# Graph attention with layer norm on eight cores: biases asked for last, the mean of x earlier, the maximum in two halves

## The diff under test

- The loads of the three biases go from the place after the second mask to the end of the load queue. The operations on GpSimd that use them come after the eighth unit of low weights (LATER = 8).
- The mean of x is reduced on VectorE two pairs ahead of the end of the scores. Global key and global value go to another bank of PSUM and no longer wait for the folded maximum.
- The running maximum stays two tiles wide to the end and is kept in two halves; each is turned and reduced by itself, and the two results are joined.
- The global query and the global scores come ahead of the first weighing, not after its second group; ScalarE takes the query ahead of the first exponentials.
- Six more dummy matmuls run in the making of Wlq Wlk^T (BETWEEN = (2, 4)).
- The sums and their splits get a buffer per row tile, in memory that the scores held. ScalarE's fills with the masked value and its scaling of the self values move.

```diff
...
 NG = KT // GT
-FOLD = 10
 SINGLES = 2
 NU = NG + SINGLES
 HIGHS = 6
 TAIL = 6
+LATER = 8
 MT = 8
...
 WARM = 3
-
-
-def top_steps_before(t):
-
-    return FOLD + 3 + t - GT * (FOLD + 1)
+BETWEEN = (2, 4)
...
         q_ps = (across, spread)
-        g_ps = top[:, 1]
+        g_ps = (spread[:], top[:, 1], top[:, 1])
+        turned_top = (across, spread)
         turned_ps = (top[:, 0], across[:])
...
                 mask_in(1)
-                wide(blv[:], blv_in)
-                wide(bgv[:], bgv_in)
-                wide(bev[:], bev_in)
                 sp.dma_start(eye_sb[:], eye).then_inc(eye_loaded, 16)
...
                 sp.dma_start(rows_sb[:, 1], mx_rows).then_inc(rows_loaded, 16)
+                wide(blv[:], blv_in)
+                wide(bgv[:], bgv_in)
+                wide(bev[:], bev_in)
                 for t in range(QT):
...
+                def keep_busy(times):
+
+                    for n in range(times):
+                        nc.tensor.matmul(s_ps[:, 0, 0:D], zeros[:, 0:P], zeros[:], start=True, stop=True)
+
                 pe.wait_ge(zeros_made, 1)
-                for n in range(WARM):
-                    nc.tensor.matmul(s_ps[:, 0, 0:D], zeros[:, 0:P], zeros[:], start=True, stop=True)
+                keep_busy(WARM)
...
                             product.then_inc(mm_made, 1)
+                    keep_busy(BETWEEN[c])
...
-                def turn_top():
-                    pe.wait_ge(eye_loaded, 16)
-                    pe.wait_ge(top_steps, top_steps_before(KT))
+                def turn_top(half):
+                    if half == 0:
+                        pe.wait_ge(eye_loaded, 16)
+                        pe.wait_ge(top_steps, NG)
+                    else:
+                        pe.wait_ge(g_val_taken, 1)
+                        pe.wait_ge(top_steps, NG + 1)
                     for t in range(QT):
                         at = slice(P * t, P * (t + 1))
-                        last = nc.tensor.transpose(across[:, at], last_top[:, at], eye_sb[:])
+                        last = nc.tensor.transpose(turned_top[half][:, at], last_top[:, half, at], eye_sb[:])
                     last.then_inc(top_turned, 1)
...
                     pe.wait_ge(late_loaded, 16)
-                    pe.wait_ge(top_steps, FOLD + 3)
                     for j in range(DC):
                         for c in range(DC):
-                            nc.tensor.matmul(g_ps[:, j:j + 1], wgk[:, c, P * j:P * (j + 1)], x_wide[:, c, 0:1],
+                            nc.tensor.matmul(g_ps[0][:, j:j + 1], wgk[:, c, P * j:P * (j + 1)], x_wide[:, c, 0:1],
                                              start=(c == 0), stop=(c == DC - 1))
                     for c in range(DC):
-                        last = nc.tensor.matmul(g_ps[:, 16:16 + D], x_wide[:, c], wgv[:, c], start=(c == 0), stop=(c == DC - 1))
+                        last = nc.tensor.matmul(g_ps[0][:, 16:16 + D], x_wide[:, c], wgv[:, c], start=(c == 0), stop=(c == DC - 1))
                     last.then_inc(g_made, 1)
                 def global_query():
                     pe.wait_ge(g_taken, 1)
-                    pe.wait_ge(g_val_taken, 1)
+                    pe.wait_ge(top_steps, NG + 1)
                     for j in range(DC):
                         for c in range(DC):
-                            last = nc.tensor.matmul(g_ps[:, j:j + 1], wgq[:, c, P * j:P * (j + 1)], g_key[:, c:c + 1],
+                            last = nc.tensor.matmul(g_ps[1][:, j:j + 1], wgq[:, c, P * j:P * (j + 1)], g_key[:, c:c + 1],
                                                     start=(c == 0), stop=(c == DC - 1))
...
                         for c in range(DC):
-                            last = nc.tensor.matmul(g_ps[:, t:t + 1], m_raw[:, c, P * t:P * (t + 1)], g_query[:, c:c + 1],
+                            last = nc.tensor.matmul(g_ps[2][:, t:t + 1], m_raw[:, c, P * t:P * (t + 1)], g_query[:, c:c + 1],
                                                     start=(c == 0), stop=(c == DC - 1))
...
                 global_key()
-                turn_top()
+                turn_top(0)
                 self_values(2)
+                turn_top(1)
+                self_values(3)
                 spread_top()
-                self_values(3)
                 global_query()
+                global_scores()
                 for g in range(NG - TAIL // GT):
                     weigh_group(g)
-                    if g == 1:
-                        global_scores()
...
                 def fill(g):
-                    if g == NG - 1:
-                        act.wait_ge(top_steps, FOLD + 3)
                     if g >= NG - 3:
...
                         keys_high(i + KR)
-                        if i < 4:
-                            fill(next(late))
+                        fill(next(late))
                         if i == 0:
                             fill(next(late))
-                    if i == 6:
-                        fill(next(late))
                 mean_of_x()
                 take_self(0)
                 take_self(1)
                 act.wait_ge(g_made, 1)
-                nc.scalar.activation(g_key[:], g_ps[:, 0:DC], ACT.Copy).then_inc(g_taken, 1)
-                nc.scalar.activation(g_val[:], g_ps[:, 16:16 + D], ACT.Copy).then_inc(g_val_taken, 1)
+                nc.scalar.activation(g_key[:], g_ps[0][:, 0:DC], ACT.Copy).then_inc(g_taken, 1)
+                nc.scalar.activation(g_val[:], g_ps[0][:, 16:16 + D], ACT.Copy).then_inc(g_val_taken, 1)
                 take_self(2)
                 take_self(3)
+                act.wait_ge(g_made, 2)
+                nc.scalar.activation(g_query[:], g_ps[1][:, 0:DC], ACT.Copy, scale=SCALE).then_inc(g_taken, 1)
                 exponentials(0)
-                act.wait_ge(g_made, 2)
-                nc.scalar.activation(g_query[:], g_ps[:, 0:DC], ACT.Copy, scale=SCALE).then_inc(g_taken, 1)
                 exponentials(1)
...
                         act.wait_ge(g_made, 3)
-                        nc.scalar.activation(rivals[:, 2], g_ps[:, 0:QT], ACT.Copy).then_inc(g_taken, 1)
+                        nc.scalar.activation(rivals[:, 2], g_ps[2][:, 0:QT], ACT.Copy).then_inc(g_taken, 1)
                     if u == 8:
                         act.wait_ge(gaps_made, 1)
                         nc.scalar.activation(shares[:], gaps[:], ACT.Exp).then_inc(shares_made, 1)
-                    if 9 <= u < 9 + QT:
-                        if u == 9:
+                    if NU - 6 <= u < NU - 6 + QT:
+                        if u == NU - 6:
                             act.wait_ge(shares_made, 1)
                             act.wait_ge(e_done, 1)
-                        n = u - 9
+                        n = u - NU + 6
                         nc.scalar.activation(e_val[:, n, ES:EW], e_val[:, n, ES:EW], ACT.Copy,
                                              scale=shares[:, 1, n:n + 1]).then_inc(self_scaled, 1)
                 def take_sums(t):
                     act.wait_ge(tail_done, t + 1)
-                    if t > 1:
-                        act.wait_ge(z_turned, t - 1)
-                        act.wait_ge(den_made, t - 1)
-                    nc.scalar.activation(z[:, t % 2], o_ps[:, t, 0:VW], ACT.Copy, scale=shares[:, 0, t:t + 1]).then_inc(z_taken, 1)
+                    nc.scalar.activation(z[:, t], o_ps[:, t, 0:VW], ACT.Copy, scale=shares[:, 0, t:t + 1]).then_inc(z_taken, 1)
                 def sums_high(t):
                     act.wait_ge(z_turned, t + 1)
-                    if t > 0:
-                        act.wait_ge(r_made, t)
-                    nc.scalar.activation(z_hi[:].rearrange("p c q -> p (c q)"), turned_ps[t % 2][:, 0:D], ACT.Copy).then_inc(z_hi_done, 1)
+                    nc.scalar.activation(z_hi[:, t].rearrange("p c q -> p (c q)"), turned_ps[t % 2][:, 0:D], ACT.Copy).then_inc(z_hi_done, 1)
...
                         keys_low(i + KR)
-                    if i == 1:
-                        pool.wait_ge(bias_loaded, 48)
-                        nc.gpsimd.tensor_tensor(bev[:], bev[:], blv[:], ALU.subtract).then_inc(bias_moved, 1)
-                        nc.gpsimd.tensor_tensor(bgv[:], bgv[:], blv[:], ALU.subtract).then_inc(bias_moved, 1)
                 pool.wait_ge(rows_loaded, 32)
                 nc.gpsimd.tensor_tensor(rows_sb[:, 1], rows_sb[:, 1], rows_sb[:, 0], ALU.add).then_inc(rows_moved, 1)
-                pool.wait_ge(rows_moved, 1)
-                nc.gpsimd.tensor_tensor(rows_sb[:, 0], rows_sb[:, 0], blv[:].unsqueeze(1).broadcast_to([P, QT, D]),
-                                        ALU.add).then_inc(rows_moved, 1)
+
+                pool.wait_ge(lo_ready, LATER)
+                pool.wait_ge(bias_loaded, 48)
+                nc.gpsimd.tensor_tensor(bev[:], bev[:], blv[:], ALU.subtract).then_inc(bias_moved, 1)
+                nc.gpsimd.tensor_tensor(bgv[:], bgv[:], blv[:], ALU.subtract).then_inc(bias_moved, 1)
                 pool.wait_ge(bias_moved, 2)
```

(75 more changed lines are left out.)

## What the kernel has to compute

```python
x_bar = mean(x, axis=0)
lQ, lK, lV = masked_x @ Wlq, x @ Wlk, x @ Wlv + blv
gQ, gK, gV = masked_x @ Wgq, x_bar @ Wgk, x_bar @ Wgv + bgv
es, eV = masked_x @ Wes, masked_x @ Wev + bev
local_scores = where(adj, lQ @ lK.T / 16, -1e9)
global_scores = gQ @ gK.T / 16
m = maximum(max(local_scores, axis=1), maximum(global_scores, es))
le, ge, ee = exp(local_scores - m), exp(global_scores - m), exp(es - m)
denom = sum(le) + ge + ee
res = le / denom @ lV + ge / denom * gV + ee / denom * eV
out = layernorm(x + maximum(res, masked_x))
```

## Where the time went without the edit

| what | value |
|---|---|
| time, median of 2 runs | 139.93 us (139.62 to 140.25) |
| the profiled execution: its own time / span of its slowest core | 138.99 / 137.2 us |
| spans of the eight cores | 132.0 to 137.2 us |
| start of the first / end of the last matmul of the scores | 13.83 / 64.05 us |
| TensorE idle, score matmuls waiting for the low part of the keys | 3.8 us, the longest 3.2 |
| TensorE idle before the global key, waiting for the mean | 2.8 us |
| step from one score matmul to the next, at full and at half clock | 0.2275 / 0.43 us |
| maximum over a pair of tiles, in one operation / over one tile | 1.23 / 0.71 us |
| subtraction for the low weights of one tile, the second | 0.68 us |

### Profiler output for the unedited kernel

The page is one execution under the profiler, slowest core; times in us unless marked ns, Lnnn a source line. Parts: engine busy times, 40 slices in busy tenths (PEclk is TensorE's granted clock), DMA queues, the critical chain, the costliest instruction groups (busy, mean ns, idle before and its releaser), DMA issues.

```text
span 137.2 us, 1907 instructions; the slowest of 8 cores (132.0 to 137.2 us)
## 1 busy us (share of the span) xinstructions
PE 120.1 (88%) x702; PEld 105.3 (77%) x702; DVE 102.4 (75%) x134; ACT 72.0 (52%) x120; POOL 53.8 (39%) x40
## 2 busy tenths in 40 slices
PE   6879999990999899999199989999999999999620
PEld 5447688870788588888189879999999999999520
DVE  6737289997069969999703798999999999046592
ACT  3045875019823959500202768888999975134500
POOL 8300299406894899999702600000000000012330
PEclk9999999999599999999955999999999999999985
DMA  2799999999998776160000000000000000000004
GB/s 69 171 254 313 309 287 24 141 311 334 344 290 264 295 223 258 31 275 5 0 0 0 0 0 5 0 0 0 5 0 0 0 0 5 0 0 0 2 0 153
DMA packets 5736, 14.99 MB, mean 109 GB/s; under 512 B 608, under 2 KB 2272, under 8 KB 5728
## 3 DMA queue, kind: packets, MB, share of 16 engines
q1 hardware_dynamic: 5728, 14.88, 38.5%
HBM read 14.35 MB, written 0.52 MB: 108 GB/s over the span
## 4 chain that ended last, share of the span: by engine, by line
PE 46%; DMA 20%; DVE 15%; ACT 5%; POOL 5%; issue 5%; SPq 1%; ACTq 1%; DVEq 0%
DMA keys_staged<-in_xT 15%; PE scores_then_sums L384 11%; PE scores_then_sums L380 11%; PE scores_then_sums L381 10%; POOL keys_low L599 5%; DVE scores_kept L704 5%; DMA masked_x_T<-in_mxT 5%; PE scores_then_sums L281 4%; ACT keys_high L464 2%; DVE top L731 2%; PE across L289 2%; PE spread L289 1%; PE top L358 1%; PE top L355 1%; PE top L374 1%
## 5 line engine op out<-in xcount | busy, mean ns | idle before, releaser
L380 PE MATMUL scores_then_sums<-values_high,weights_high 128*128 128x258 f32 x128 | 32.7, 287 | 0.2 <-ACT weights_high L496 0.2
L381 PE MATMUL scores_then_sums<-values_low,weights_high 128*128 128x256 f32 x128 | 32.1, 281 | 0.0
L281 PE MATMUL scores_then_sums<-queries_high,keys_high 128*128 128x512 f32 x62 | 25.0, 403 | 3.8 <-POOL keys_low L599 3.8
L704 DVE COPY_PREDICATED scores_kept<-mask,scores_then_sums 128x1024 f32<-128x1024 uint8 x15 | 19.9, 1329 | 9.0 <-PE scores_then_sums L281 8.0
L599 POOL TENSOR_TENSOR keys_low<-keys_staged,keys_high 128x1024 fp32r<-128x1024 f32 x7 | 16.8, 2401 | 20.1 <-ACT keys_high L464 20.1
L281 PE MATMUL scores_then_sums<-queries_low,keys_high 128*128 128x512 f32 x62 | 24.6, 397 | 0.0
L281 PE MATMUL scores_then_sums<-queries_high,keys_low 128*128 128x512 f32 x62 | 24.6, 397 | 0.0
L380 PEld LDWEIGHTS scores_then_sums<-values_high,weights_high 128*128 128x128 f32 x128 | 24.2, 189 | 0.4 <-ACT weights_high L496 0.3
L381 PEld LDWEIGHTS scores_then_sums<-values_low,weights_high 128*128 128x128 f32 x128 | 24.2, 189 | 0.0
L384 PE MATMUL scores_then_sums<-values_high,weights_low 128*128 128x258 f32 x128 | 22.0, 285 | 0.5 <-DVE weights_low L759 0.5
L759 DVE TENSOR_TENSOR weights_low<-scores_kept,weights_high 128x1024 fp32r<-128x1024 f32 (+1 forms) x18 | 20.8, 1158 | 1.7 <-ACT scores_kept L497 1.6
(11 more groups left out here) (128 smaller groups left out, 156.3 us busy)
## 6 DMA issues: line engine op xcount, KB each, us to landing
keys_staged<-in_xT SPq DMA_DIRECT2D x8, 512.0 KB, 8.3
values_staged<-in_x_keys SPq DMA_DIRECT2D x8, 512.0 KB, 9.5
mask<-in_mask SPq DMA_DIRECT2D x3, 512.0 KB, 7.7
global_weights<-in_wlate SPq DMA_DIRECT2D x1, 768.0 KB, 12.5
wlq_wlk_T<-in_wqk SPq DMA_DIRECT2D x2, 256.0 KB, 4.5
masked_x_T<-in_mxT SPq DMA_DIRECT2D x2, 256.0 KB, 6.3
keys_staged<-in_x_rows SPq DMA_DIRECT2D x1, 512.0 KB, 3.5
keys_staged<-in_mx_rows SPq DMA_DIRECT2D x1, 512.0 KB, 4.4
```

The costliest lines, as they stand in the source:

```text
L281: last = nc.tensor.matmul(to, a(c), b(c), start=(c == 0 and n == 0), stop=(c == DC - 1 and n == 2))
L380: nc.tensor.matmul(o_ps[:, t, 0:VW], high, v_hi[:, p], start=(p == 0), stop=False)
L381: nc.tensor.matmul(o_ps[:, t, 0:D], high, v_lo[:, p], start=False, stop=False)
L704: nc.vector.copy_predicated(kept[:, t:t + GT], mask_sb[:, t // MT % 2, t % MT:t % MT + GT], s_ps[:, t % (2 * GT):t % (2 * GT) + GT]).then_ ...
```

## Forecast, written ahead of the run

Until about 47 us the kernel was taken to wait for key blocks, then at the turn for the first weights. Sum: 139.9 - 6 (keys, maximum) - 5 (turn) + 0.7 (dummies) + 0.8 (GpSimd), about 130.4 us, range 127.2 to 134.5.

## Timing with the edit

Run time went down by 5.8%.

The kernel after takes 132.4 us, the median of 11 runs (130.99 to 134.84), against 139.73 us of before on the same chips. The ratio to before is 0.9425, 95% interval 0.9378 to 0.9471: 5.75% less time. The ratio compares only runs in the faster of two states of the chip, so it is not the quotient of the two medians. The profiled execution took 131.36 us, with spans of 126.9 to 129.4 us; core 0 is the slowest and is shown unless another is named.

What follows compares the result with a forecast made beforehand.

Steps and rivals of the forecast that it cites:

- the place of the three bias loads: After the first masks in the load queue: some 5 us lost in a slow DMA stretch, delaying the next key block.
- Keys ahead of TensorE and a wide maximum: Score matmuls: biases asked for last, they end at about 57.5 us, not 64.05; VectorE follows closer; together about 6 us gained.
- The turn between the scores and the weighing: Last maximum to first weights, 8.4 us: early mean, global key and value fill TensorE's idle time; some 5 us gained.
- TensorE's clock staying up: At the turn: with the idle time for the mean filled, TensorE no longer runs half-clocked; part of the some 5 us.
- Six dummy matmuls: Before the queries: hold TensorE some 4 us, mostly within its wait and repaid by an earlier clock rise; 0.7 us lost.
- GpSimd's bias work beside the weighing: In the weighing: GpSimd's 6.8 us of bias work slows VectorE's subtractions beside it; about 0.8 us lost.

## Afterwards

### Why the prediction was right, and where it was not

**The main cause is the place of the three bias loads.** The forecast of 130.4 us had the direction and the range right (132.4 us; the ratio 0.9425 stands for 8 us of 139.7). With the loads alone put back into their old place the kernel with all other edits took 0.9948 of before (0.9862 to 1.0035). In that place they hold up the key blocks: in the kernel before, at 20.6 to 24.0 and 24.0 to 27.4 us, the slowest core moved 24 and 137 GB/s, in the kernel after 320 and 301 (its slowest core). It is what they read that is slow, not their place as such: with three loads of the same size and packets there, but each partition reading a row of its own, the rate was 348 and 289 GB/s and the time 0.9544 of before. They carry the gain only together with the rest of the change: moved alone they gave 2.1% (the last paragraph of this section).

**Keys ahead of TensorE and a wide maximum, forecast as about 6 us: 5.4 measured.** The forecast took off 0.7 for the dummies in another term; the 5.4 have them in, so it is 5.3 against 5.4. The last maximum ended at 62.38 us instead of 67.74 on the slowest cores, 4.3 of it by an earlier end of the score matmuls (59.71 for 64.05) and 1.0 by VectorE following closer (2.67 us behind them for 3.69). How much of it is the wide maximum's was not tried by itself. The keys are not fully ahead: TensorE still idled 1.5 us, now for the sixth key block, which took 10.39 us from its issue.

**The turn between the scores and the weighing, forecast as some 5 us with TensorE's clock staying up: this step failed, and 2.5 us came.** (With the 0.8 that the forecast took off for GpSimd's work, 4.2 against 2.5, nearly all of what the forecast missed.) The 5 were counted on core 2 of the kernel before, whose 60.42 us from the last maximum to the last sums (ScalarE's taking of the last row tile's weighted sums) were the longest of all (58.95 to 59.24 on the others), and only up to 85.8 us, where the global scores behind the first two weighing groups end; the third group started there, 17.9 us after the last maximum. Two things came between.

The first is the clock, which did not stay up: on seven of eight cores the granted clock fell. On core 0 TensorE was busy 3.74 of 4.00 us at 66 to 70 us, with transposes, with 24 products of one column and with the first products of the weighing, and 0.57 was granted in the 6 us behind. There the third group started 15.5 us after the last maximum, and the stretch was 57.9 us, on core 1 as well. On core 2, which kept 1.00, the third group started after 12.5 us: at that point the 5 us were there.

The second is VectorE. Its last subtraction ended 46.9 us after the last maximum on all eight cores, and on core 2 TensorE came to it early and idled 1.2 us. So even at full clock the stretch was 56.58 us. An estimate from these numbers: without that wait it is 55.4, the 60.42 less 5; the wait costs 1.2 of the forecast and the fallen clock on core 0 another 1.3. On the five cores between, the clock was down for a shorter time (1.00 again from 72 us on core 4, from 76 us on core 0), TensorE shows no wait for VectorE, and the stretch is 56.6 as well. Core 2 of the kernel after by stretch:

```profile
core 2: us, PE busy (x) PEld busy (x) DVE busy (x) ACT busy (x) POOL busy (x), PEclk, DMA share, GB/s
66.00:70.00 4.00, 4.00 (x34) 4.00 (x35) 3.10 (x6) 3.67 (x8) 0.00 (x0) 1.00 0.00 0
70.00:76.00 6.00, 6.00 (x52) 6.00 (x51) 5.59 (x7) 4.72 (x7) 0.00 (x0) 1.00 0.01 3
```

its wait for VectorE (who <- for whom: us, times, longest):

```profile
PE scores_then_sums L387 <- DVE weights_low L751: 1.2, 2, 0.9
```

and its chain behind the turn, by line:

```profile
by line: DVE weights_low L751 33.5%; DVE scores_kept L746 25.8%; issue 10.9%; PE scores_then_sums L387 5.0%; PE scores_then_sums L391 4.5%; PE scores_then_sums L388 4.5%; ACT weights_high L501 4.0%; ACT scores_kept L502 3.6%; PE top L280 1.
```

The chain follows VectorE because of that wait near the end; TensorE is no less full. VectorE's 18 subtractions (of the high part, for the low weights) and 18 shifts (of the scores by the maximum) are 42.4 us of the stretch; TensorE's 16 groups, at some 2.86 us from one start to the next on core 2, come to 45.8, an estimate. VectorE's lines (busy us, mean ns):

```profile
L751 DVE TENSOR_TENSOR weights_low<-scores_kept,weights_high 128x1024 fp32r<-128x1024 f32 (+1 forms) x18 | 22.8, 1267 | 1.5 <-ACT scores_kept L502 1.4
L746 DVE TENSOR_TENSOR scores_kept<-scores_kept,spread 128x1024 f32<-128x1024 f32 (+1 forms) x18 | 19.6, 1093 | 0.7 <-PE spread L354 0.7
```

That VectorE stands behind the clock is shown by the kernel with the global scores put back behind the second group: three of its cores kept the full clock through the turn, their stretch was 56.6 us again, and TensorE idled 0.6 us for VectorE. That TensorE in turn stands close behind VectorE is shown by the kernel with GpSimd's work moved ahead: VectorE's subtractions took 1.2 us less in all, the clock fell on all eight cores, and the stretch of seven was shorter by 0.2 only. Why the clock fell on seven cores and not on core 2 stays open; with the 16 one-column products of the global scores moved back it still fell on five cores, at other times. The Trainium skill, in "TensorE: Matmul & The Clock Gate", section "Part 1: The HAM clock gate", says that the clock is gated by how busy the array has been recently; the trace agrees that it falls to half (0.50 on core 0 at 70 to 74 us) and comes back under work (1.00 from 76 us on).

**Six dummy matmuls, forecast as 0.7 us lost: none shows.** ScalarE could begin on the masked input 0.62 us later than before (9.00 for 8.38), yet the first score matmul began at 13.64 instead of 14.06 us (the 13.83 in the table of before is the start of the last query matmul). The twelve query matmuls took 3.7 us instead of 4.7, the first of them 0.49 instead of 0.80. The dummies were not taken out by themselves, so that this is their doing is likely and not shown.

**GpSimd's bias work beside the weighing, forecast as 0.8 us lost: 0.2 against the same work at the turn.** The collisions are there, three subtractions of 1.56, 2.80 and 2.30 us for 1.22 on core 0, two of them here:

```profile
84.16 1.56 DVE L751 TENSOR_TENSOR weights_low<-scores_kept,weights_high 128x1024 fp32r<-128x1024 f32 x1
...
86.28 2.21 POOL L629 TENSOR_TENSOR self_values<-self_values,bev 128x1024 f32<-128x1024 f32 x1
...
86.77 2.80 DVE L751 TENSOR_TENSOR weights_low<-scores_kept,weights_high 128x1024 fp32r<-128x1024 f32 x1
```

but with that work moved ahead to the turn the stretch of most cores fell only from 56.58 to 56.39 us. The Trainium skill, in "SBUF — State Buffer", section "SBUF: two separate sides", has a VectorE operation with two SBUF inputs and a GpSimd operation that reads SBUF exclude each other for a whole instruction; the trace agrees: with GpSimd's sums at the turn and the global scores behind the second group, one subtraction took 2.55 us for 0.69 beside a GpSimd sum.

The parts are not additive. The loads moved alone, in the kernel before, took 0.9792 (0.9685 to 0.9899): what was won up to the last maximum was partly lost behind it, where on core 2 TensorE waited 2.8 us for the mean, then ran at 0.65 and 0.50, and the stretch to the last sums was 62.1 us, the longest. The rest of the change without the loads' new place, which is the kernel with the loads put back, shortened that stretch as in the kernel after (56.6 to 58.0 us), and the ratio was 0.9948 all the same: its last maximum ended as late as before, at 68.83 us on the slowest core, because the keys set that time.

### What to carry to other kernels

Look at the rate in GB/s beside the busy share of the DMA queues: queues that are full and move a tenth of the usual rate can be held up by one kind of load, as by the biases here, and a small load that is needed late belongs behind the large ones that are needed soon. Size a stage on all cores and not on the one that happens to be slowest, and when one engine's wait is taken away, ask when the next engine's last piece comes due in that stage (here VectorE's last subtraction, 46.9 us after the last maximum) before claiming the difference.

### What the runs showed of the hardware

- With 0.39 MB of broadcast rows in the queue, each the same 1 KB read by 128 partitions, the queues of core 2 were full for 6.8 us (share 1.02 and 1.00) and moved 24 and 137 GB/s; with as many bytes read from rows of their own the same stretches of the slowest core went at 348 and 289 GB/s.
- TensorE's granted clock fell from full (2.4 GHz) to half (1.2 GHz) on seven cores, on core 0 with the engine shown busy 3.74 of 4.00 us at 66 to 70 us, and not on the eighth (4.00 of 4.00 there), which ran the same program.
- A VectorE subtraction of 0.69 us took 2.55 us beside a GpSimd sum over SBUF of 2.41 us.
